# A two-round mixture of experts on one core: rounds by a token's lower and higher expert, GpSimd's program written out, token lists made in quarters

## What was changed

Round 0 takes each token's lower-numbered chosen expert and round 1 the higher one. Seven experts can occur in either, so a round has 38 groups, not 39. A row of the table carries the token's eight combine weights, of which only those of its two chosen experts are ever used, and the kernel picks the column by the group's expert (one more register load on VectorE for each group). For that the logits go through ScalarE into SBUF, and one exponential covers the eight logits and the eight sorted ones. GpSimd's expert stage is a plain sequence of instructions with constant addresses and semaphore counts, not loops, and its DMAs read the index lists directly where a copy of four columns went ahead of each group. The one-hots of tiles, lanes and marked tiles are made a quarter of the batches at a time. A mark is the bit pattern of a half that stands for a token's number; all 64 matmuls add into one bank of 76 columns, and a shift of the sum's bits gives the number back. Some small constants move from the first passes to the time after GpSimd's part of `attend`.

```diff
 SUB = GROUP // P
-GROUPS = TOKENS // GROUP + EXPERTS - 1
+GROUPS = TOKENS // GROUP + EXPERTS - 2
 TILES = GROUPS * SUB
...
-ROW = 2 * DIM + 2
...
 PR = 2 * DIM
+ROW = 2 * DIM + EXPERTS
...
 SKIPPED = 16384
+F16_ONE_UP = 1 << 10
+F32_BITS = (127 - 15) << 10
+LISTED_ZERO = F32_BITS + F16_ONE_UP
...
-    resume = -(-(GROUPS + L_G2) // LANES)
+    resume = -(-(GROUPS + 2 * L_G2) // LANES)
...
-                    sp.wait_ge(a_p2, m + 1)
+                    sp.wait_ge(a_comb, m + 1)
...
+            pool.memset(ones16, 1.0)
+            pool.iota(iota16, [[1, P]], base=0, channel_multiplier=0, allow_small_or_imprecise_dtypes=True)
+            pool.iota(iota_g, [[GROUP, GROUPS]], base=0, channel_multiplier=0, allow_small_or_imprecise_dtypes=True)
+            pool.iota(mark_i, [[ROWS, BATCH]], base=F16_ONE_UP, channel_multiplier=1).then_inc(s_const, 1)
...
             pool.wait_ge(r_index, 1)
-
-            def indices_of(g, r):
-
-                pool.tensor_copy(ring_idx[:, r * 4:r * 4 + 4], index[:, bass.ds(g * 4, 4)]).then_inc(x_idx, 1)
-
-            indices_of(0, 0)
-
-            def group(i, k, n, rnd):
-                if is_step(i, k, GROUPS + L_G2):
+            for i in range(ALL + L_G2):
+                if i == GROUPS + L_G2:
                     for r in range(LANES):
                         pool.wait_ge(x_out[r], 32 * len(range(r, GROUPS, LANES)))
-                if isinstance(i, int):
-
-                    for g in late_loads(i + k):
-                        r = g % LANES
-                        pool.wait_ge(x_rows_in[r], 32 * len(range(r, g + 1, LANES)))
-                        pool.wait_ge(x_tr, g + 1)
-                        for s in range(SUB):
-                            pool.indirect_dma_start(row_buf[r * SUB + s], None, table[1],
-                                                    bass.IndirectOffsetOnAxis(ap=ring_idx[:, r * 4 + s:r * 4 + s + 1], axis=0)).then_inc(x_late_in[g - GROUPS], 16)
-                if live(i, k, 0, ALL):
-                    g, r = i + k, k % LANES
-                    source = table[1] if round_of(i, k, 0, rnd) == 1 and not is_late(g) else table[0]
-                    wait_apart(pool, x_idx, g + 1)
+                for g in late_loads(i):
+                    r = g % LANES
+                    pool.wait_ge(x_rows_in[r], 32 * len(range(r, g + 1, LANES)))
+                    pool.wait_ge(x_tr, g + 1)
+                    for s in range(SUB):
+                        pool.indirect_dma_start(row_buf[r * SUB + s], None, table[1],
+                                                bass.IndirectOffsetOnAxis(ap=index_in[:, g * SUB + s:g * SUB + s + 1], axis=0)).then_inc(x_late_in[g - GROUPS], 16)
+                if i < ALL:
+                    g, r = i, i % LANES
+                    if g == GROUPS:
+                        pool.wait_ge(r_index, 2)
+                    after(pool, x_out[r], g // LANES * 32)
+                    source = table[1] if g >= GROUPS and not is_late(g) else table[0]
                     for s in range(SUB):
                         pool.indirect_dma_start(row_buf[r * SUB + s], None, source,
-                                                bass.IndirectOffsetOnAxis(ap=ring_idx[:, r * 4 + s:r * 4 + s + 1], axis=0)).then_inc(x_rows_in[r], 16)
-                if live(i, k, L_G2, ALL):
-                    g, r = i + k - L_G2, (k - L_G2) % LANES
-                    first = round_of(i, k, L_G2, rnd) == 0
-                    wait_apart(pool, x_sum, g + 1)
+                                                bass.IndirectOffsetOnAxis(ap=index_in[:, g * SUB + s:g * SUB + s + 1], axis=0)).then_inc(x_rows_in[r], 16)
+                if i >= L_G2:
+                    g, r = i - L_G2, (i - L_G2) % LANES
+                    pool.wait_ge(x_sum, g + 1)
                     for s in range(SUB):
-                        rows = row_buf[r * SUB + s] if first else row_buf[r * SUB + s][:, X2:X2 + DIM]
-                        pool.indirect_dma_start(table[1] if first else out_rows, bass.IndirectOffsetOnAxis(ap=ring_idx[:, r * 4 + 2 + s:r * 4 + 3 + s], axis=0), rows, None,
+                        rows = row_buf[r * SUB + s] if g < GROUPS else row_buf[r * SUB + s][:, X2:X2 + DIM]
+                        pool.indirect_dma_start(table[1] if g < GROUPS else out_rows, bass.IndirectOffsetOnAxis(ap=index_out[:, g * SUB + s:g * SUB + s + 1], axis=0), rows, None,
                                                 bounds_check=TOKENS - 1, oob_is_err=False).then_inc(x_out[r], 16)
-                if live(i, k, -1, ALL):
-
-                    if is_step(i, k, GROUPS - 1):
-                        pool.wait_ge(r_index, 2)
-                    after(pool, x_out[(k + 1) % LANES], n * 32 + (k + 1) // LANES * 32)
-                    indices_of(i + k + 1, (k + 1) % LANES)
-            expert_steps(pool, group)
             for r in range(LANES):
                 pool.wait_ge(x_out[r], 32 * len(range(r, ALL, LANES)))
...
-                    after(pe, a_topi, m - 1)
+                    after(pe, a_ranked, m - 1)
...
-                pe.wait_ge(r_tiles, rnd + 1)
...
                         pe.wait_ge(r_lane, 4 * rnd + q + 1)
-                    mm = pe.matmul(psum[:, LIST_BANK[rnd], q * TILES:(q + 1) * TILES], lanes[:, :, b], tiles[:, :, b], start=(b % w == 0), stop=(b % w == w - 1))
+                        pe.wait_ge(r_tiles, 4 * rnd + q + 1)
+                    mm = pe.matmul(psum[:, LIST_BANK[rnd], 0:TILES], lanes[:, :, b], tiles[:, :, b], start=(b == 0), stop=(b == BATCH - 1))
                 mm.then_inc(r_list, 1)
...
-                    dve.wait_ge(a_egap, m + 1)
-                    dve.tensor_scalar(den[:, r2, :], egap[:, r2, :], WSCALE, WSCALE, ALU.mult, ALU.add).then_inc(a_den, 1)
+                    dve.wait_ge(a_exps, m + 1)
+                    dve.tensor_scalar(den[:, r2, :], exps[:, r2, :, 1, 1], WSCALE, WSCALE, ALU.mult, ALU.add).then_inc(a_den, 1)
...
-                    wait_apart(dve, a_logit, m + 1)
-                    for j in range(2):
-                        last = dve.max(top[:, r2, j, :], psum[:, 6 + r2, j * 8:j * 8 + 8])
+                    wait_apart(dve, a_ranked, m + 1)
+                    for j in range(2):
+                        last = dve.max(ranked[:, r2, j, 1, :], ranked[:, r2, j, 0, :])
                     last.then_inc(a_top, 1)
...
-                    dve.reciprocal(slot2(m * 2, PR, 1).rearrange("p b w -> p (b w)"), den[:, r2, :]).then_inc(a_p1, 1)
+                    dve.reciprocal(inv[:, r2, :], den[:, r2, :]).then_inc(a_inv, 1)
...
-                    dve.tensor_tensor(gap[:, r2, :], top[:, r2, :, 1], top[:, r2, :, 0], ALU.subtract).then_inc(a_gap, 1)
...
+                    dve.tensor_tensor(below[:, r2].rearrange("p j t e -> p j (t e)"), ranked[:, r2].rearrange("p j t e -> p j (t e)"),
+                                      ranked[:, r2, :, 1, 0:1].to_broadcast([P, 2, 2 * EXPERTS]), ALU.subtract).then_inc(a_below, 1)
+                    for j in range(2):
+                        last = dve.max_index(topi[:, r2, j, :], ranked[:, r2, j, 1, :], ranked[:, r2, j, 0, :])
...
-                    dve.wait_ge(a_p1, m + 1)
-                    dve.tensor_tensor(slot2(m * 2, PR + 1, 1).rearrange("p b w -> p (b w)"), slot2(m * 2, PR, 1).rearrange("p b w -> p (b w)"),
-                                      egap[:, r2, :], ALU.mult).then_inc(a_p2, 1)
+                    dve.wait_ge(a_inv, m + 1)
+                    dve.tensor_tensor(slot2(m * 2, PR, EXPERTS), exps[:, r2, :, 0, :], inv[:, r2, :].unsqueeze(2).to_broadcast([P, 2, EXPERTS]),
+                                      ALU.mult).then_inc(a_comb, 1)
...
+            chain(dve.tensor_tensor(by_expert[:, 0:BATCH], choice[:, 0, :], choice[:, 1, :], ALU.min),
+                  dve.tensor_tensor(by_expert[:, BATCH:], choice[:, 0, :], choice[:, 1, :], ALU.max))
             hot = onehot.rearrange("p (r b e) -> p r b e", r=ROUNDS, e=EXPERTS)
-            dve.tensor_tensor(hot, choice.unsqueeze(3).to_broadcast([P, ROUNDS, BATCH, EXPERTS]),
+            dve.tensor_tensor(hot, by_expert.rearrange("p (r b) -> p r b", r=ROUNDS).unsqueeze(3).to_broadcast([P, ROUNDS, BATCH, EXPERTS]),
...
-            def hot_tiles(rnd):
-
-                dve.tensor_tensor(tile_one.rearrange("p (n b) -> p n b", b=BATCH),
-                                  tile_of[:, rnd * BATCH:(rnd + 1) * BATCH].unsqueeze(1).to_broadcast([P, TILES, BATCH]),
-                                  tile_no.rearrange("p (n b) -> p n b", b=BATCH), ALU.is_equal).then_inc(r_ones, 1)
-
-            def mark_tiles(rnd):
-
-                dve.wait_ge(r_ones, rnd + 1)
-                dve.tensor_tensor(tile_hot.rearrange("p (n b) -> p n b", b=BATCH), tile_one.rearrange("p (n b) -> p n b", b=BATCH),
-                                  mark[:].unsqueeze(1).to_broadcast([P, TILES, BATCH]), ALU.mult).then_inc(r_tiles, 1)
+            def one_hots(rnd, q):
+
+                b = slice(q * (BATCH // 4), (q + 1) * (BATCH // 4))
```

(120 more changed lines are left out.)

## The computation

```python
x = x + xattn(layernorm(x), ctx, ctx)
# xattn(q, k, v): score = softmax(einsum('bci,bcj->bij', k, q) / 16, axis=0); einsum('bci,bij->bcj', v, score)
x = x + ffn(layernorm(x))
# ffn, for T = 8192 tokens, H = 256, F = 512, E = 8, K = 2:
logits = einsum('th,eh->te', x, router_w)
topk_logits, topk_idx = top_k(logits, 2)
probs = softmax(topk_logits)                      # combine[t, topk_idx] += probs
hmid = gelu(einsum('th,efh->etf', x, w1) + b1)
y = einsum('etf,ehf->eth', hmid, w2) + b2
out = einsum('eth,te->th', y, combine)
```

## Baseline

| | |
|---|---|
| median of 3 runs | 853.51 us (850.11 to 854.28) |
| profiled execution | 850.98 us, span 849.2 us, mean granted clock 0.945 |
| TensorE (PE) busy | 751.6 us, 89% |
| VectorE (DVE) busy | 622.8 us, 73% |
| GpSimd (POOL) busy | 565.4 us, 67% |
| ScalarE (ACT) busy | 388.0 us, 46% |
| gathers of rows, round 0 and 1 | 86 + 70 indirect DMAs, mean 1087 and 1061 ns on GpSimd |
| scatters of rows, round 0 and 1 | 78 + 78 indirect DMAs, mean 1022 and 1016 ns on GpSimd |

### One profiled run, no edit

How to read it: one execution, slowest core, us unless ns; L and a number is a source line. 1 busy time by engine, 2 the same in 40 slices (tenths; PEclk the granted TensorE clock), 3 DMA queues, 4 the chain that set the end, 5 groups by cost and what they waited for, 6 DMA issues and landing times. The chain is left out here.

```text
span 849.2 us, 22604 instructions
## 1 busy us (share of the span) xinstructions
PE 751.6 (89%) x5931; PEld 642.1 (76%) x5932; DVE 622.8 (73%) x1520; ACT 388.0 (46%) x716; POOL 565.4 (67%) x737
## 2 busy tenths in 40 slices
PE   6999998799999544999999899999789999999995
PEld 5778886678878443997888787889569887878775
DVE  6998999899999777876666566466356665666664
ACT  3555666376776611444443443234234434434432
POOL 5664777688887305667767777646677676776774
PEclk9999999799999656999999999889899999999998
DMA  7887875368887602445544545534444344344340
GB/s 236 252 261 238 240 226 158 122 206 268 270 266 253 208 17 75 143 160 156 167 149 149 167 153 161 156 101 118 128 139 135 119 126 132 102 128 132 106 133 5
DMA packets 82200, 137.20 MB, mean 162 GB/s; under 512 B 10075, under 2 KB 55140, under 8 KB 82032
## 3 DMA queue, kind: packets, MB, share of 16 engines
q0 software_dynamic: 23104, 68.43, 26.9%
q1 hardware_dynamic: 59056, 68.26, 25.8%
HBM read 94.56 MB, written 47.59 MB: 167 GB/s over the span
## 5 line engine op out<-in xcount | busy, mean ns | idle before, releaser
L1062 ACT ACTIVATE work<-psum,b1T 128x256 f32<-128x256 f32 x312 | 130.7, 470 | 289.0 <-PE psum L682 288.9
L705 PE MATMUL psum<-w2T_high,slots 128*128 x1248 | 212.8, 276 | 15.8 <-issue 9.4
L682 PE MATMUL psum<-work,w1T_high 128*128 128x256 f16 x1248 | 211.7, 275 | 2.5 <-ACT work L1070 2.5
L705 PE MATMUL psum<-w2T_low,slots 128*128 x624 | 172.1, 276 | 0.0
L682 PE MATMUL psum<-work,w1T_low 128*128 128x256 f16 x624 | 171.6, 275 | 0.0
L954 DVE CAST slots<-work 128x512 f16<-128x512 f32 x156 | 70.2, 450 | 116.9 <-ACT work L1062 114.9
L705 PEld LDWEIGHTS psum<-w2T_high,slots 128*128 128x128 f16 x1248 | 117.8, 99 | 38.1 <-issue 23.9
L682 PEld LDWEIGHTS psum<-work,w1T_high 128*128 x1248 | 122.8, 99 | 18.1 <-issue 2.9
L563 PE MATMUL psum<-slots,work 128*128 (+1 forms) x512 | 123.4, 391 | 6.7 <-ACT slots L993 5.9
L528 POOL DMA_INDIRECT slots<-rows_first,slots x86 | 93.5, 1087 | 52.1 <-POOL slots L506 25.9
L563 PEld LDWEIGHTS psum<-slots,work 128*128 128x128 f32 x512 | 93.9, 192 | 31.3 <-issue 15.4
(11 more groups left out here) (125 smaller groups left out, 1108.7 us busy)
## 6 DMA issues: line engine op xcount, KB each, us to landing
work<-in_ctx SPq DMA_DIRECT2D x96, 256.0 KB, 3.5
rows_first<-slots SPq DMA_DIRECT2D x32, 514.0 KB, 3.9
slots<-in_x SPq DMA_DIRECT2D x32, 256.0 KB, 3.9
work<-in_L_ffn_w SPq DMA_DIRECT2D x32, 256.0 KB, 3.2
work<-in_x SPq DMA_DIRECT2D x32, 256.0 KB, 3.1
slots<-rows_first,slots POOLq DMA_INDIRECT x86, 3.7
rows_second<-slots POOLq DMA_INDIRECT x78
slots<-rows_second,slots POOLq DMA_INDIRECT x78, 3.6
```

Of the source, the lines that this page charges most:

```text
L682: mm = pe.matmul(h, w1T[pw][:, f, c, bass.ds(e * P, P)], xT[r2][:, (px * HC + c) * GROUP:(px * HC + c + 1) * GROUP], start=(c == 0 and px ...
L705: mm = pe.matmul(y, act16[r2][pa][:, f * GROUP + s * P:f * GROUP + (s + 1) * P], w2T[pw][:, f, bass.ds(e * DIM, DIM)], start=(f == 0 and p ...
L1062: last = act.activation(act32[r2][:, f * GROUP:(f + 1) * GROUP], psum[:, 2 + 2 * r2 + f // 2, (f % 2) * GROUP:(f % 2 + 1) * GROUP], ACT.Ge ...
```

## Expected

It took GpSimd to bound the expert stage, with TensorE taking over after the change. 853.5 - 20 - 12 - 5.4 gave about 816, and part of GpSimd's second-list wait gone gave 813 us, range 797 to 830 us eight times in ten.

## On the chip

Faster: a run takes 6.2% less time than it did.

The changed kernel takes 800.92 us (median of 4 runs, 800.47 to 801.84) against 853.89 us for the kernel before on the same chip (850.11 to 856.7): a ratio of 0.9384, 95% interval 0.9346 to 0.9422, or 53 us less.

A forecast was written before the change was run, and what follows sets the result against it.

The forecast's parts named there:

- GpSimd sets the pace, and TensorE takes over: Expert stage: GpSimd's group cycle of 6.12 us falls below TensorE's, which then bounds at about 5.85 us, saving 20 us.
- The copy and the wait for it: GpSimd's expert-stage cycle: removing the index copy (0.40 us) and 0.83 us behind it leaves about 5.2 us a group.
- Two groups fewer: Expert stage: two groups fewer, at 6.1 us each, save 12 us.
- The listing: First token listing, in quarters: TensorE ends about 4 us earlier, index arithmetic is about 1.4 us shorter; 5.4 us saved.
- one more hop through ScalarE: Ahead of VectorE's maximum: an extra ScalarE hop per pair of batches costs an estimated 0 to 5 us over 32 pairs.
- The second listing as a new cost to TensorE: Second listing: its 64 matmuls now lie on TensorE's own path, costing an estimated 5 to 11 us.
- a shorter wait of GpSimd's: Before the rounds change: GpSimd's wait at the second list shrinks, taking the forecast from about 816 to 813 us.
- The drain between the rounds: Between the rounds: the drain stays, where a 50 us window had TensorE busy for 40.26 us; no saving counted.
- The way to the other side: Expert stage: TensorE granted 0.90 throughout, 6.5 us a group, 50 us more, about 863 us; no separate chance given.

## Afterwards

### Why the prediction was right, and where its steps were not

**GpSimd sets the pace, and TensorE takes over: right, with both sides mis-sized.** I had a group at 6.12 us before and at 5.85 us after, 0.27 us for each of 76 groups, 20 us. The starts of TensorE's transposes, of which each group has eight, show 5.69 us after, and before a mean of 6.35 us over 24 intervals between groups and 6.25 us over 31. That is about 0.6 us, in 55 intervals, 33 us. The 20 us were the term furthest off, and that the time still fell within the range is in part luck: the other errors below take some of it back. The 6.12 us was a single cycle, one of the shorter ones. The 5.84 us for TensorE was busy time over instructions in a window of the kernel before in which TensorE also waited, and it came out above the 5.69 us that a group takes without waits. "Perfetto Trace Analysis" in the Trainium skill, section "Identifying the Most-Contended Engine", says that TensorE's busy share is a poor measure of how near it is to its limit, as matmuls are pipelined, and names the share of weight loads among the better ones. The traces of the two kernels agree: from 350 to 500 us the busy time rose by 5% (142.31 to 150.00 us), the weight loads' by 9% (124.10 to 135.65 us), and the instructions run by 8%. The right number was to be had in the kernel before: its third to tenth group were already 5.69 us apart.

**The copy and the wait for it were what GpSimd lost: the step that failed.** I took all of the 0.83 us behind the copy as the price of waiting for it, and expected the loops' end to help. The main cause of the measured outcome is narrower: GpSimd waited for its own copy with two wait instructions, one for 1 and one for the count, and behind such a pair the next indirect DMA mostly began 0.80 to 1.09 us after the copy, against 0.27 or 0.58 us behind a single wait. That held GpSimd's cycle of a group, 6.3 us on average, above TensorE's 5.69 us. Why the pair takes longer is not shown. With the copy and a single wait put back in the changed kernel it took 803.59 us; with the same copy and pairs of waits, 845.39 us; with GpSimd's whole old stage, loops included, 839.51 us; the changed kernel takes 800.92 us. So the pair is worth about 42 us where there is a copy, the copy with a single wait under 3 us, and the loops show no cost. GpSimd's part put alone into the kernel before made it 814.58 us, against 852.25 us beside it: about 38 of the 53 us.

**Two groups fewer, 12 us: right.** With 39 groups a round instead of 38 the changed kernel took 815.13 us, 14.2 us more, of which 2 x 5.69 = 11.4 us are the groups themselves.

**The listing, 5.4 us: right as a stage, not in the sum.** Making the token lists in quarters was to save 5.4 us. From the first one-hot the first list is ready 5.8 us sooner (4.3 by TensorE's end, 1.5 by the index arithmetic). But the stage before it ended 5.8 us later, so the two cancel. I had allowed 0 to 5 us for one more hop through ScalarE for each pair of batches, and put none of it in the sum. Of the 5.8 us, 2.1 us stood before that stage (GpSimd's first product of 640 columns began at 155.94 against 153.88 us), 3.3 us came by its last such product (276.67 against 271.26 us) and 0.4 us behind it. The trace shows no wait of VectorE for ScalarE in the attention stage from 176 to 270 us, in either kernel. VectorE was never idle there, and its round of a pair took 3.98 us where it took 3.86 us, with GpSimd's product of 640 columns running 1.54 us against 1.44 us beside it. Why the product is longer, and whether it holds VectorE up, was not tried.

**The second listing as a new cost to TensorE, and a shorter wait of GpSimd's for it: wrong.** Its 64 matmuls stood in TensorE's program before as well; that interval took 18.65 us before and 17.88 us after. I had taken 3 us off for a shorter wait of GpSimd's. That wait grew from 9.14 to 12.59 us, and it did not show in the time: the intervals behind it are 5.69 us in both kernels. So the gain here is 0.8 us.

**The drain between the rounds:** I left it out of the sum; it is 4.4 us shorter (33.3 us for its four intervals, from 37.7 us). GpSimd's faster refill goes with it: with GpSimd's whole old stage put back into the changed kernel it was 36.4 us.

**The way to the other side, TensorE at a clock of 0.90 throughout, did not come.** The mean granted clock was 0.949, against 0.945, and 1.00 in both long stretches of full work.

**The balance.** The forecast had 40.5 us of gain. The profiled executions differ by 50.6 us: 13 us more by the pace and 4 us by the drain, less the listing's 5 us that the later start took and 2 us at the second listing. The medians differ by 53 us, 2 us more, and no trace shows where those lie.

### What to carry to other kernels

Two engines in a pipeline share one threshold: work taken from the slower pays until it meets the other's cycle, and nothing beyond. Read both cycles as the distance between the same instruction of neighbouring groups, over many groups and in a stretch where the engine waits for nothing, not from busy time. When a change rewrites a program, compare the gaps between its instructions before calling a loop or a copy the cost; here a second wait instruction between the engine's own copy and the next DMA was worth more than both.

### What the runs showed of the hardware that I had not expected

**A pair of waits for an engine's own copy.** In the changed kernel with the copy put back, an indirect DMA of GpSimd followed the copy by 0.27 us at the least behind one wait for it, and by 0.77 us at the least behind two, though the first of the two (for 1) had long been met. With a copy that nobody waited for it was 0.15 to 0.17 us. Ahead of the scatters the same pair cost nothing: 0.30 us with it and without it. Nor did two waits cost anything behind a copy in the kernel before, where neither was for the copy: 0.17 us.

**A VectorE operation of two columns took over 4 us beside a GpSimd iota.** Timelines of the changed kernel, VectorE's and GpSimd's:

```profile
289.68 4.24 DVE L770 TENSOR_SCALAR smax<-smax 128x2 f32<-128x2 f32 x1
```

```profile
289.33 4.56 POOL L493 IOTA slots<- 128x4864 f16 x1 [1.88 <-DMA rows_first<-slots]
```

It takes 0.16 us elsewhere. The iota ended at 293.89 us and the small operation at 293.92 us. The kernel before shows the same, 4.57 us beside an iota of 4.67 us. "SBUF — State Buffer" in the Trainium skill, section "SBUF: two separate sides", says that GpSimd and the two-port modes of VectorE share a pair of ports, which the instruction that comes first holds to its end. The trace agrees, as the iota began first and the small operation ended 0.03 us behind it; that the operation ran in such a mode is not shown. It stands just ahead of the listing, on the path; moving the iota was not tried.

**The listing's matmuls at half clock.** The second listing comes in the midst of full work at a granted clock of 1.00, and the clock falls while it runs. Busy time per window of the changed kernel:

```profile
522.00:529.00 7.00, 7.00 (x61) 6.63 (x60) 4.39 (x9) 2.59 (x5) 4.94 (x6) 1.00 0.56 180
529.00:535.00 6.00, 6.00 (x39) 6.00 (x38) 0.00 (x0) 0.00 (x0) 3.58 (x4) 0.57 0.68 193
535.00:541.00 6.00, 6.00 (x37) 4.92 (x36) 0.51 (x2) 0.84 (x2) 0.00 (x0) 0.58 0.21 38
```

TensorE went over to matmuls of 76 columns at 526.08 us, and in the two windows behind 529 us the mean clock was 0.57 and 0.58; from 530 to 539 us it was 0.50, the lower of its two levels, 1.2 GHz. The 64 small matmuls took 10.68 us, about as long as the first listing's 10.79 us, which ran at a granted clock of 0.50 throughout. The kernel before fell in the same way, to 0.57 from 546 to 558 us.
